# Rows of ones in the key stacks: written by GpSimd behind the third pieces, not by ScalarE

### Which function is being tuned?

```python
def _L0_attn_ref(x, Wq, Wk, Wv, Wo):
    ...
    q = (x @ Wq.T).reshape(Bb, Tt, H, HD).transpose(0, 2, 1, 3)
    k = (x @ Wk.T).reshape(Bb, Tt, H, HD).transpose(0, 2, 1, 3)
    v = (x @ Wv.T).reshape(Bb, Tt, H, HD).transpose(0, 2, 1, 3)
    attend = _attend_mask(Tt)
    logits = jnp.einsum('bhqd,bhkd->bhqk', q, k) * SCALE
    logits = jnp.where(attend[None, None, :, :], logits, -jnp.inf)
    weights = jax.nn.softmax(logits, axis=-1)
    ...
    out = jnp.einsum('bhqk,bhkd->bhqd', weights, v)
    out = out.transpose(0, 2, 1, 3).reshape(Bb, Tt, Dd)
    return out @ Wo.T
...
x = L0_attn_x
x = x + 0.5 * _L0_ffn_ref(_layernorm(x, axis=-1), L0_ffn_gate_w, L0_ffn_w1, L0_ffn_b1, L0_ffn_w2, L0_ffn_b2)
x = x + _L0_attn_ref(_layernorm(x, axis=-1), L0_attn_Wq, L0_attn_Wk, L0_attn_Wv, L0_attn_Wo)
x = x + 0.5 * _L0_ffn_ref(_layernorm(x, axis=-1), L0_ffn_gate_w, L0_ffn_w1, L0_ffn_b1, L0_ffn_w2, L0_ffn_b2)
return x
```

### Which lines change?

The event `K_ONES` moves from ScalarE to GpSimd. ScalarE copied ones from a tile at quarters 45, 53, ..., 101. GpSimd writes them with a memset, in the quarter of the third piece of chunks 2 to 9 and behind it in program order, which is quarters 7, 20, 34, 48, 61, 80, 90 and 107; it then waits for its own memset before it goes on.

```diff
+        ONES_FROM = 2
...
-        OPENING = {'ORDER_HEADS': -55, 'WBACK': -52, 'FOLD': 174, 'K_ONES': 45, 'FILL': 20, 'QK_APART': 1, 'STACK': 4, 'STACKS': 12}
+        OPENING = {'ORDER_HEADS': -55, 'WBACK': -52, 'FOLD': 174, 'FILL': 20, 'QK_APART': 1, 'STACK': 4, 'STACKS': 12}
...
                     end(done + 2, "PIECE3", n, c)
+                    if first and ONES_FROM <= 4 * n + c < ONES_FROM + 2 * HG:
+                        end(done + 2, "K_ONES", n, c)
...
-                for i in range(2 * HG):
-                    end(OPENING["K_ONES"] + 8 * i, "K_ONES", *divmod(i, HG))
...
-                        elif kind == "K_ONES":
-                            stack, h = n
-                            act.activation(k_stack[stack][KROWS:SROWS, h, :].rearrange("p (a b) -> p a b", b=P),
-                                           ones[KROWS:SROWS, :].unsqueeze(1)
-                                           .to_broadcast([SROWS - KROWS, (T + 2 * WINDOW) // P, P]),
-                                           ACT.Copy).then_inc(S["k_ones"], 1)
...
+                        elif kind == "K_ONES":
+                            g, c = n
+                            i = 4 * g + c
+                            stack, h = divmod(i - ONES_FROM, HG)
+                            pool.wait_ge(S["piece3_ready"], i + 1)
+                            pool.memset(k_stack[stack][KROWS:SROWS, h, :], 1.0).then_inc(S["k_ones"], 1)
+                            pool.wait_ge(S["k_ones"], i - ONES_FROM + 1)
```

### Where does the old version spend its time?

One profiled execution on the slowest core, in us unless ns is written; L12 is line 12 of the kernel. 1 busy time (PEld: TensorE's weight loads), 2 busy tenths in 40 slices (PEclk: granted clock), 3 DMA queues, 4 the chain that ended last, 5 costly groups with the idle time before them and its releaser, 6 DMA issues.

```text
span 848.2 us, 50575 instructions
## 1 busy us (share of the span) xinstructions
PE 811.2 (96%) x21504; PEld 615.0 (72%) x21505; DVE 735.8 (87%) x2788; ACT 626.2 (74%) x1394; POOL 511.3 (60%) x880
## 2 busy tenths in 40 slices
PE   9898999999999999999999999999999999999997
PEld 8555677767787777677778777766878778776675
DVE  7898799998987899998987789998897789999964
ACT  2258978888877667888787766789787766788971
POOL 3212556986554566887554556799555556665872
PEclk9999999999999999999999999999999999999999
DMA  7732124342213235442222235433221333424003
GB/s 232 119 83 72 65 72 129 98 126 73 82 58 118 87 103 165 117 127 74 80 77 84 65 125 160 143 96 98 68 85 58 92 112 105 143 74 131 7 27 107
DMA packets 93210, 83.55 MB, mean 98 GB/s; under 512 B 17584, under 2 KB 92208, under 8 KB 92976
## 3 DMA queue, kind: packets, MB, share of 16 engines
q1 hardware_dynamic: 91376, 78.91, 30.4%
q10 hardware_dynamic: 1600, 1.31, 0.9%
HBM read 20.66 MB, written 8.39 MB: 34 GB/s over the span
## 4 chain that ended last, share of the span: by engine, by line
PE 69%; DVE 12%; ACT 7%; POOL 6%; issue 5%; DMA 1%; ACTq 0%; DVEq 0%; POOLq 0%
PE bank L1127 14%; PE bank L1075 11%; PE bank L1109 11%; PE bank L964 10%; PE bank L947 7%; PE bank L979 7%; DVE bank L1533 6%; PE bank L1149 3%; ACT probs L1253 3%; PE bank L933 2%; POOL xn L1280 1%; DVE stats L715 1%; POOL probs L1337 1%; DVE row_max L1533 1%; ACT k_stack L1257 1%
## 5 line engine op out<-in xcount | busy, mean ns | idle before, releaser
L1253 ACT ACTIVATE probs<-bank 128x384 f32<-128x384 f32 (+1 forms) x1024 | 458.3, 480 | 145.8 <-PE bank L1109 129.3
L1533 DVE CUSTOM_DVE_ANT_0 bank<-bank,con 128x288 f32<-128x288 f32 x1024 | 495.8, 516 | 64.1 <-PE bank L1075 56.8
L1075 PE MATMUL bank<-k_stack,q_stack 96*32 96x288 bf16 x4096 | 330.4, 288 | 7.2 <-DVE row_max L1533 2.4
L1109 PE MATMUL bank<-q_stack,k_stack 99*32 99x288 bf16 (+3 forms) x4096 | 325.9, 284 | 8.1 <-ACT probs L1253 5.5
L1127 PE MATMUL bank<-probs,v_sb 128*32 128x128 f32 x5888 | 311.8, 272 | 6.3 <-POOL probs L1337 3.2
L1332 POOL TENSOR_SCALAR_AFFINE_SELECT probs<-probs 128x512 f32<-128x512 f32 x240 | 155.3, 647 | 166.3 <-ACT probs L1253 165.7
L1127 PEld LDWEIGHTS bank<-probs,v_sb 128*32 128x32 f32 x5888 | 197.5, 110 | 39.0 <-issue 6.3
L1075 PEld LDWEIGHTS bank<-k_stack,q_stack 96*32 96x32 bf16 x4096 | 132.4, 96 | 67.6 <-DVE row_max L1533 19.4
L1109 PEld LDWEIGHTS bank<-q_stack,k_stack 99*32 99x32 bf16 x4096 | 129.5, 95 | 60.3 <-ACT probs L1253 39.1
L1337 POOL TENSOR_SCALAR_AFFINE_SELECT probs<-probs 128x512 f32<-128x512 f32 x240 | 153.0, 638 | 19.3 <-ACT probs L1253 19.3
L964 PE MATMUL bank<-xnT,wqk_sb 128*32 128x256 f32 x2048 | 160.7, 381 | 0.6 <-DVE neg_max L1555 0.5
(11 more groups left out here) (124 smaller groups left out, 736.2 us busy)
## 6 DMA issues: line engine op xcount, KB each, us to landing
q_stack<-pieces SPq DMA_DIRECT2D x384, 64.0 KB, 2.7
k_stack<-pieces SPq DMA_DIRECT2D x364, 64.0 KB, 2.7
x_ring<-in_x SPq DMA_DIRECT2D x28, 512.0 KB, 4.8
out_x<-x_ring SPq DMA_DIRECT2D x15, 512.0 KB, 4.0
attn<-in_x SPq DMA_DIRECT2D x4, 512.0 KB, 5.9
wback_sb<-in_wback SPq DMA_DIRECT2D x8, 256.0 KB, 4.8
k_stack<-pieces ACTq DMA_DIRECT2D x20, 64.0 KB, 3.6
q_stack<-neg_max SPq DMA_DIRECT2D x48, 16.0 KB, 2.2
```

What stands on the lines that cost most here:

```text
L1075: last = pe.matmul(a_ring[i % len(a_ring)][SP * s:SP * (s + 1), 0:WIN], q_stack[g % 2][0:KROWS, h, q:q + SP], k_stack[g % 2][0:KROWS, h, q ...
L1109: last = pe.matmul(score_bank(i)[SP * s:SP * (s + 1), start:final], k_stack[g % 2][0:SROWS, h, WINDOW + P * j + SP * s:WINDOW + P * j + SP ...
L1253: act.activation(probs[:, j % 4, h, c0:c1], score_bank(i)[:, c0:c1], ACT.Exp, scale=LOGIT_SCALE).then_inc(S["exp_ready"], 1)
L1533: dve.tensor_tensor_reduce(out=a_ring[i % len(a_ring)][:, 0:WIN], in0=a_ring[i % len(a_ring)][:, 0:WIN], in1=mask, scale=1.0, scalar=con[: ...
```

### How long did it take before?

| of the kernel before | |
|---|---|
| time, median of 3 runs | 852.9 us (848.76 to 853.25) |
| the profiled execution | 850.0 us, its span 848.2 us |
| TensorE (PE) busy | 811.2 us, 96% |
| VectorE (DVE) busy | 735.8 us, 87% |
| ScalarE (ACT) busy | 626.2 us, 74% |
| GpSimd (POOL) busy | 511.3 us, 60% |
| the eight copies of ones on ScalarE | 2.12 us each, the first at 50.1 us, the last at 90.9 us |

### Faster or slower?

The kernel needs nearly the same time, 0.45% less.

The changed kernel took 846.9 us (median of 10 runs, 845.02 to 848.8), the kernel before 850.86 us (10 runs, 848.76 to 853.37). The ratio is 0.9955, with a 95% interval of 0.9939 to 0.9972: 3.8 us faster, between 2.4 and 5.2 us. The profiled execution took 847.98 us.

The account below looks back on a forecast made before the run. The prediction took ScalarE to hold the chain of waits from 50 to 93 us, TensorE right behind; 3.3 us of TensorE's idle time plus about 1.2 us made 4.5 us less, giving 848.4 us, range 844 to 852.5 us.

Parts of the forecast that it names:

- The whole 9.2 us that the copies had on the chain would not come back: From 40 to 100 us the copies held 9.2 us of the chain; not all returns, because TensorE stands right behind.
- TensorE's idle time gives 3.3 us: From 56 to 92 us TensorE idled 4.0 us against 0.7 us at the steady rate, so 3.3 us can be gained.
- Another 1.2 us for what busy time hides: About 1.2 us more gain, an estimate, for what TensorE's busy time hides and for the waits up to 97 us.
- The last memsets cost at most a fraction of a microsecond: The last two memsets, near 84 and 98 us, delay corner cuts some 2.8 us, costing at most a fraction of a microsecond.
- A memset takes up to 2.8 us: A GpSimd memset of 2304 elements of a row takes up to 2.8 us, by 0.31 us for 256.
- Nothing later gives it back: Behind the opening no gain is lost, since the order of events is fixed and everything there starts earlier.
- The strongest way to the other side, memsets that are slow or that slow VectorE: Memsets take 4.9 us or slow VectorE, cuts come late, products wait: 857 us; slower by over 0.5% had chance 0.08.

### Why was the prediction right, and where it was not?

The main cause of the gain is that ScalarE lost four copies of ones, 2.12 us each, between 70 and 93 us, where the chain of waits ran over it time and again. ScalarE, GpSimd and the others keep a fixed order of instructions, so the start of one GpSimd instruction at 97 us, measured from another at 61 us, shows what the stretch between them took: it came 3.51 us earlier in the changed kernel. With GpSimd's memsets kept and the copies put back as extra work on ScalarE it came 0.01 us later than before the change. With only the last four copies taken away it came 3.17 us earlier, with only the first four 0.35 us (the first two of these stand ahead of the instruction that is measured from, and moved it by 0.05 us). The times say the same of the whole program: ratio 0.9955 (0.9939 to 0.9972) with the copies gone, 1.0015 (0.9993 to 1.0037) with the memsets and the copies. Against the gain stands one loss: the eighth memset makes corner cuts late and costs 1.2 us, so that 2.3 us are left at 112 us.

- **The time.** Predicted were 848.4 us, between 844 and 852.5 us; measured were 846.9 us. The forecast was 4.5 us of gain from 852.9 us; timed were 3.8 us (2.4 to 5.2 us), and a repetition had the ratio 0.9957, 3.7 us. The changed kernel came in below the forecast although the gain was smaller, because more runs put the kernel before at 850.86 us. That 3.8 us are so near to 4.5 us is in part luck: the traces account for 2.3 us.
- **The whole 9.2 us that the copies had on the chain would not come back.** Right. 3.5 us of the 9.2 us came back.
- **TensorE's idle time gives 3.3 us.** Too much by 0.9 us. Between the GpSimd instructions at 61 and 112 us, and with the memsets placed so that none is in the way, TensorE's idle time fell from 4.42 to 2.01 us, by 2.4 us (in the changed kernel to 3.01 us). The forecast took 1.3 of the 1.66 us of idle time from 56 to 72 us as to be had; taking the first four copies away brought 0.4 us in all, because VectorE's row maxima, one behind the other, end at nearly the same time.
- **Another 1.2 us for what busy time hides.** Right in size: TensorE's busy time for the same 1138 matmuls fell from 47.06 to 46.01 us, by 1.05 us (by 0.88 us in the changed kernel). The forecast gave no working for its size, so this is luck in part. Together 2.4 and 1.05 us are the 3.5 us, where the forecast had 4.5 us.
- **The last memsets cost at most a fraction of a microsecond.** This step failed, as did the size of the idle time above. The eighth memset costs 1.2 us of the 3.5 us. It starts at 94.6 us, takes 2.01 us, and stands on GpSimd ahead of four corner cuts; TensorE's products of probabilities and values wait for the second of them until 98.05 us. I had read the distance between a cut and the product that needs it from the list of events, more than a step of some 3 us, and had not added up what stands in that distance: the third piece (1.16 us), the memset, the cuts. With all memsets a chunk earlier the same place lost nothing (48.0 us between the GpSimd instructions at 61 and 112 us instead of 49.2 us). The seventh, at 81 us, stands ahead of cuts too and cost nothing that these distances show: with memsets and copies both in the kernel it was 36.14 us to the instruction at 97 us, with the copies alone 36.13 us.
- **A memset takes up to 2.8 us.** It takes 2.01 us, each of the eight.
- **Nothing later gives it back.** Not shown either way. Measured from the GpSimd instruction at 61 us, the lead of the profiled execution was 2.3 us up to 166 us and 0.6 us at 190 us, after the granted clock of TensorE had fallen there. But in a second execution of the same kernel the lead went from 2.3 to 0.9 us between 131 and 168 us without a fall, and was 3.2 us at 540 us. By 766 us, where GpSimd writes its last third piece, the two had leads of 1.8 and 2.0 us. Where the clock falls differs between executions of this and nearly this kernel (28, 40, 176 or 388 us, or nowhere). The timed gain of 3.8 us is 1.5 us over the 2.3 us at 112 us, and where that comes from is not known.
- **The strongest way to the other side, memsets that are slow or that slow VectorE.** It did not come. VectorE's strips while the seventh memset ran (changed kernel, 81.45 to 83.46 us; count, busy time, mean ns), and then in a stretch of the kernel before in which GpSimd did nothing (85 to 88.2 us):

```profile
L1535 DVE CUSTOM_DVE_ANT_0 bank<-bank,con 128x288 f32<-128x288 f32 x4 | 1.9, 523 | 0.8 <-PE bank L1076 0.7
```

```profile
L1533 DVE CUSTOM_DVE_ANT_0 bank<-bank,con 128x288 f32<-128x288 f32 x3 | 1.6, 526 | 1.7 <-PE bank L1075 1.7
```

The Trainium skill, SBUF — State Buffer, Who interferes with whom, says that a VectorE instruction with at most one SBUF input, outside the modes that use two ports, does not contend with GpSimd. The strip has one input in PSUM (`bank`) and one in SBUF (`con`), and with that rule the trace agrees, if the strip runs outside those modes, which no run here shows: 523 ns with the memset running, 526 ns with GpSimd idle. These are four strips and three.

For the copies the Trainium skill, ScalarE: Activation LUTs, What ACT_TABLE_LOAD costs, has 186 ns and 0.833 ns for each element of a row, for an instruction with immediate scale and bias. For 2304 elements that is an estimate of 2.11 us; the trace has 2.12 us.

### What carries over to other kernels?

Work on the chain of waits is worth what stands behind it, not its length on the chain: look for the next engine that ends a little earlier (VectorE here made 8.5 us of copies worth 0.4 us, and the next 8.5 us worth 3.2 us). Work that is moved to an engine with idle time still has to be placed: add up everything that stands on that engine between it and the next instruction that another engine waits for. And where run times scatter by more than the effect, measure the distance between two instructions of the fixed order, one ahead of the change and one close behind it. Close behind, because the distance says little far off: up to 112 us it repeated to 0.01 us, and behind it the leads drifted by up to 2.8 us.

### What did the runs show of the hardware?

TensorE's granted clock fell to 0.50 in six of the eight profiled executions, not at the same place in all: at 28 us in three, at 40 us in two (the kernel before is one of them), at 388 us in one of these two once more, and at 176 us in the changed kernel (windows of the kernel after; the clock is the third number from the end):

```profile
174.00:176.00 2.00, 1.20 (x35) 0.81 (x28) 1.97 (x9) 1.53 (x4) 2.00 (x4) 0.89 0.15 44
176.00:178.00 2.00, 2.00 (x16) 1.57 (x8) 0.22 (x2) 0.96 (x2) 1.80 (x3) 0.50 0.34 114
```

0.50 is the lower of the two levels, 1.2 GHz instead of 2.4 GHz. In the window in which it began to fall (0.89) TensorE was busy for 1.20 of 2 us. The lead over the kernel before, from piece 7, went from 2.1 to 0.6 us between third pieces 17 and 18. In the kernel before the clock did not fall there, though TensorE was busy for just 1.43 and 1.08 of 2 us in the windows from 174 and 176 us.

In the two kernels run side by side one fell in the opening and the other did not. First the changed kernel, then the one with the memsets a chunk earlier:

```profile
24.00:26.00 2.00, 0.43 (x4) 0.19 (x2) 1.76 (x3) 1.29 (x3) 1.15 (x1) 1.00 0.42 126
...
28.00:30.00 2.00, 2.00 (x18) 0.85 (x14) 0.63 (x4) 0.00 (x0) 0.00 (x0) 0.50 0.99 117
```

```profile
24.00:26.00 2.00, 0.00 (x0) 0.00 (x0) 2.00 (x2) 0.55 (x2) 1.94 (x2) 1.00 0.56 147
...
28.00:30.00 2.00, 2.00 (x38) 1.34 (x31) 2.00 (x9) 0.60 (x1) 0.00 (x0) 1.00 0.72 81
```

In both TensorE was nearly idle from 24 to 26 us (0.43 and 0.00 us busy); the first was at 0.50 from 28 to 30 us, the second stayed at 1.00. Third piece 3 started at 34.60 us in the first and at 32.62 us in the second, 2.0 us apart. Of these, 0.4 us were there at the first third piece (18.60 against 18.19 us), ahead of the fall, so the fall cost at most 2.0 us and its share is not separated. What decides whether it falls is not shown.
